# Second attention with units at other slots, compact keys and values, and products without a reader in TensorE's waits

## Chip, cores and metric

The kernel runs on one core of a Trainium2 chip. The metric is device microseconds of one execution. TensorE does the matrix products, VectorE and ScalarE work on its results, POOL (GpSimd) does small elementwise work and issues the indirect DMAs, and SP (SyncE) issues all other DMAs. Before the change the median of three runs was 649.63 us (649.54 to 649.86).

## The reference

Eight batches of 112 rows of 256 numbers go through two layers; each layer is a cross attention to 375 context rows of 128 and a mixture of 8 experts, both with a layer norm in front and the residual added behind.

```python
x = x + _L0_xattn_ref(_layernorm(x), ctx_512, ctx_512, ...)      # one head, 256 wide
x = x + _L0_ffn_ref(_layernorm(x), ...)      # Sinkhorn (20 iterations) over the logits, top 2 of 8, inner size 1024
x = x + _L1_xattn_ref(_layernorm(x), ctx_512, ctx_512, ...)      # 16 heads of 16, softmax(q k / 4) v, then Wo
x = x + _L1_ffn_ref(_layernorm(x), ...)      # softmax router, top 2 of 8, inner size 512
```

An expert is `down(silu(gate(x)) * up(x))`; the two chosen results of a row are added with their weights.

## The kernel before

The work runs in six stages: first attention, first routing, first experts, second attention, second routing, second experts. Every engine has its own program; they meet by semaphores only, and each engine executes in the order of its program.

*Routing.* `routing(lay)` exists on TensorE, ScalarE and VectorE. VectorE picks the two best experts of each row and writes a mask (L1350). TensorE counts the mask (L708) and ranks the rows within their experts (L712 to L717). VectorE makes from that the expert of each of the 21 tiles of 128 slots (`te`, L1363) and one-hot matrices (L1380). TensorE loads the experts' offsets from `te` into registers, four of them (`READ_FIRST`, L725), multiplies the one-hots ("inverse", L729), and loads eight more (`READ_THEN`, L733). The other nine are loaded in `turn_x`, one a tile. From the inverse VectorE makes the gather indices (`gi`, L1386) and POOL issues 21 gathers (L521).

*Pieces.* The keys and values of the second attention depend on the context only and are made during the first routing, in 32 pieces, four to a batch (`piece`, L668 to L681): keys 0 and 1, values 0 and 1, and behind the last of them products that subtract the rounded keys, from which ScalarE makes the low half. TensorE runs three pieces ahead, one behind each of 20 Sinkhorn column sums, five more before the mask's products, and the last four, batch 7's, between rank and inverse. ScalarE rounds them out of the banks (L1019 high keys, L1023 low keys, L1032 and L1035 values) into buffers for two batches that lie at the start of `region`. SP stores them (`kv_out`): the high half twice, the low half once, the values once. Values are stored with each head widened from 16 to 32 columns, of which the 17th is one. A stored quarter of the keys holds a constant that carries the shift of the softmax (`kones`). ScalarE waits for the stores of batch b-2 before it writes the keys of batch b, and for all stores before the experts, because `xThi` and `xTlo` lie on the same memory.

*Experts.* Tiles of 128 slots run in phases, four in the first layer and two in the second, each over 21 tiles: twelve gate and up products of 512 columns (L774), two transposes (L785), six down products (L797). In a first phase `turn_x` also transposes the gathered rows of the next tiles (L743). Weights come in chunks of 768 KB through `stage` (`chunk_in`), and ScalarE and VectorE split them into two halves of 16 bits for the next phase. At the end of the last phase POOL scatters the results (L528) and SP reads them back (`results_in`).

*Second attention.* For each batch 16 heads pass four steps: a score product (L895) whose row maximum VectorE takes (L1526), three transposed products with the shift included (L906), the exponential on ScalarE (L1142), and, a quad of heads at a time, the product with the values (L921). Scores run one batch ahead. Between the heads stand *units*, the small steps of the batches before and after: `xnT1` (transpose the normal rows, L844), `q` (L849), `place0`, `place1` (put the heads in place, L857), `shift0`, `shift1` (L864), `avT` (L868), `cat` (L872), `wo` (output projection, L877), `xnT2` and `logits` (L881). The table `UNITS` names for each slot h of a batch the unit and the distance of its batch, and `BEFORE` those that come before the loop. TensorE takes the units of two slots behind their two heads; ScalarE and VectorE take the reading side one head later. Units use two banks in turn, so each waits for the reader of the one before the last (`taken`). POOL computes the roots of the layer norms and splits the query (`q_parts`).

## Time and profile before

| | |
|---|---|
| median of three runs | 649.63 us |
| the profiled execution | 651.96 us |
| its span in the profile | 650.2 us |
| TensorE busy | 542.6 us, 83% |
| VectorE busy | 423.2 us, 65% |
| ScalarE busy | 316.0 us, 49% |
| POOL busy | 125.8 us, 19% |
| mean DMA rate, bytes moved | 138 GB/s, 89.77 MB |

The page gives each engine's busy time, the span in 40 slices with the clock that TensorE was granted in tenths of full speed, the chain of work that ended last, and the costliest groups of instructions by line. A slice is 16.3 us. PE is TensorE, PEld its weight loads, DVE VectorE, ACT ScalarE, SPq the DMA queue of SP. Busy time of TensorE is longer at the lower clock for the same work, so it is read together with the clock.

### The profile page before, as it was taken

The numbers are of one execution on the slowest core, as the hardware profiler recorded it, in microseconds if no ns is written. First come the engines' busy times: TensorE is split into PE (matmuls) and PEld (weight loads), VectorE is DVE, ScalarE is ACT, GpSimd is POOL, SyncE is SP. The second block draws the span as 40 slices with busy tenths as digits, with TensorE's granted clock in tenths as the row PEclk, the third lists the DMA queues.
The fourth block names the chain that finished last, engine by engine and source line by source line (L and its number), as shares of the span: only waits on it lengthen the run. The fifth ranks groups of instructions, "written<-read, shape, count | busy, mean of one in ns | idle before, by whom it ended". The sixth has DMA issues, their size and how long they took to land.

```text
span 650.2 us, 13170 instructions
## 1 busy us (share of the span) xinstructions
PE 542.6 (83%) x3993; PEld 369.5 (57%) x3993; DVE 423.2 (65%) x1168; ACT 316.0 (49%) x751; POOL 125.8 (19%) x155
## 2 busy tenths in 40 slices
PE   6987688771999999999997499999988449999990
PEld 5865444441666566666664267767766236666650
DVE  3688555550677688788786477788882346774554
ACT  1456454450788555464554035555564017873320
POOL 4111200004700000000466100111100047102440
PEclk9989655575899999999999558999995559999995
DMA  8645543457554344445463932333331226521116
GB/s 233 203 165 168 210 154 131 161 180 247 161 164 139 110 142 150 142 121 172 139 204 122 222 129 66 110 106 104 97 120 29 88 72 195 129 91 35 57 66 186
DMA packets 35933, 89.77 MB, mean 138 GB/s; under 512 B 4584, under 2 KB 23472, under 8 KB 35840
## 3 DMA queue, kind: packets, MB, share of 16 engines
q1 hardware_dynamic: 31840, 77.94, 38.5%
q0 software_dynamic: 4032, 11.02, 5.8%
q8 instruction: 38, 0.62, 0.4%
q14 instruction: 23, 0.19, 0.1%
HBM read 68.10 MB, written 22.38 MB: 139 GB/s over the span
## 4 chain that ended last, share of the span: by engine, by line
PE 65%; DVE 18%; issue 6%; DMA 6%; ACT 3%; POOL 1%; SPq 1%; POOLq 0%; DVEq 0%; ACTq 0%
PE bank L774 25%; PE bank L797 11%; DVE region L1526 6%; PE bank L785 4%; PE bank L921 2%; PE bank L674 2%; DMA region<-normal_rows,gi 2%; PE bank L849 2%; PE bank L743 2%; PE bank L895 1%; DMA keys<-region 1%; PE bank L877 1%; PE bank L906 1%; PE bank L697 1%; PE bank L598 1%
## 5 line engine op out<-in xcount | busy, mean ns | idle before, releaser
L774 PE MATMUL bank<-whi,region 128*128 x504 | 172.8, 385 | 0.0
L1229 DVE SCALAR_TENSOR_TENSOR wlo<-stage,whi 128x768 f16<-128x768 f32 x96 | 91.3, 958 | 17.0 <-ACT whi L969 16.5
L1090 ACT ACTIVATE sg<-bank 128x256 f32<-128x256 f32 x126 | 48.4, 384 | 104.3 <-PE bank L774 103.8
L774 PE MATMUL bank<-wlo,region 128*128 x252 | 97.1, 385 | 0.0
L1422 DVE SCALAR_TENSOR_TENSOR hh<-bank,sg 128x256 f32<-128x256 f32 x126 | 53.2, 423 | 59.8 <-ACT sg L1090 52.6
L528 POOL DMA_INDIRECT token_results<-region,si x42 | 47.9, 1140 | 209.3 <-DVE region L1436 208.4
L969 ACT ACTIVATE whi<-stage 128x768 f16<-128x768 f32 x96 | 80.5, 847 | 0.1
L1142 ACT ACTIVATE region<-bank 125x336 f32<-125x336 f32 x128 | 54.9, 454 | 47.2 <-PE bank L906 45.6
L774 PEld LDWEIGHTS bank<-whi,region 128*128 128x128 f16 x504 | 50.0, 99 | 48.5 <-issue 3.1
L1526 DVE TENSOR_REDUCE region<-bank 112x1 f32<-112x375 f32 x128 | 65.1, 538 | 9.8 <-PE bank L895 9.1
L797 PE MATMUL bank<-whi,hThi 128*128 x252 | 68.8, 273 | 1.0 <-DVE hTlo L1428 0.8
L797 PE MATMUL bank<-whi,hTlo 128*128 x252 | 68.7, 273 | 0.0
L797 PE MATMUL bank<-wlo,hThi 128*128 x252 | 68.7, 273 | 0.0
L521 POOL DMA_INDIRECT region<-normal_rows,gi x42 | 42.2, 1006 | 103.1 <-DVE gi L1386 91.0
L1428 DVE TENSOR_TENSOR hTlo<-bank,hThi 128x256 f16<-128x256 f32 x126 | 52.3, 415 | 2.3 <-ACT hThi L1097 2.3
L785 PE MATMUL bank<-ident,hh 128*128 128x128 f32 x252 | 48.4, 274 | 1.1 <-DVE hh L1422 0.9
L1097 ACT CAST hThi<-bank 128x256 f16<-128x256 f32 x126 | 47.1, 374 | 3.9 <-PE bank L785 3.9
L895 PE MATMUL bank<-wlo,region 64*112 64x375 f16 x128 | 40.9, 390 | 6.6 <-DVE region L1526 6.6
L785 PEld LDWEIGHTS bank<-ident,hh 128*128 128x128 f32 x252 | 34.0, 141 | 19.0 <-DVE hh L1422 2.8
L906 PE MATMUL bank<-region,wlo 64*125 64x112 f16 x384 | 42.3, 246 | 1.0 <-ACT region L1142 1.0
L1436 DVE SCALAR_TENSOR_TENSOR region<-bank,region 128x256 f32<-128x256 f32 x84 | 34.9, 416 | 2.4 <-PE bank L797 2.3
L774 PEld LDWEIGHTS bank<-wlo,region 128*128 128x128 f16 x252 | 25.0, 99 | 17.2 <-issue 0.8
(234 smaller groups left out, 863.2 us busy)
## 6 DMA issues: line engine op xcount, KB each, us to landing
stage<-in_wst SPq DMA_DIRECT2D x48, 768.0 KB, 4.2
values<-region SPq DMA_DIRECT2D x8, 750.0 KB
wlo<-keys SPq DMA_DIRECT2D x8, 750.0 KB, 11.3
region<-values SPq DMA_DIRECT2D x8, 750.0 KB
keys<-region SPq DMA_DIRECT2D x24, 187.5 KB
whi<-token_results SPq DMA_DIRECT2D x16, 224.0 KB, 5.5
normal_rows<-xn SPq DMA_DIRECT2D x2, 896.0 KB, 6.3
normal_rows<-xn SPq DMA_DIRECT2D x8, 224.0 KB, 3.1
```

Of the source, the lines that this page charges most:

```text
L528: pool.indirect_dma_start(out=y_dram, out_offset=bass.IndirectOffsetOnAxis(ap=si[:, s:s + 1], axis=0), in_=yacc[:, s, :], in_offset=None). ...
L774: last = pe.matmul(pb[par][:, :], st[:, s, k, :], mvg[:, w, ds(off + k * 2 * FC, 2 * FC)], start=(n == 0), stop=(n == 3 * KD - 1))
L785: last = pe.transpose(pb[2 + par][:, k * 128:(k + 1) * 128], hh[:, par, k * 128:(k + 1) * 128], ident[:])
L797: last = pe.matmul(pb[4 + par][:, 0:D], st[:, par, k, :], mvg[:, w, ds(off + KD * 2 * FC + k * D, D)], start=(n == 0), stop=(n == 3 * (FC ...
L906: last = pe.matmul(pb[3 + n % 2][0:KC, j * T:(j + 1) * T], kpk[r:r + 64, b % 3, g, j * KC:(j + 1) * KC], qpk[r:r + 64, b % 3, g, :], start ...
L969: nc.scalar.mul(whi[:, c[0], ds(c[1] * EW + half * (EW // 2), EW // 2)], stage[:, v, half * (EW // 2):(half + 1) * (EW // 2)], WSCALE).the ...
L1090: nc.scalar.activation(sg[:, par, :], pb[par][:, 0:FC], ACT.Silu, scale=1.0 / WSCALE).then_inc(S("silu_ready"), 1)
L1142: nc.scalar.activation(eT[:, n % (2 * HP), :], pb[3 + n % 2][0:KC, 0:NKC * T], ACT.Exp, scale=DK ** -0.5).then_inc(S("e_ready"), 1)
L1229: nc.vector.scalar_tensor_tensor(wlo[:, w, at], stage[:, v, half * (EW // 2):(half + 1) * (EW // 2)], WSCALE, whi[:, w, at], ALU.mult, ALU ...
L1422: nc.vector.scalar_tensor_tensor(hh[:, par, :], pb[par][:, FC:2 * FC], 1.0 / WSCALE, sg[:, par, :], ALU.mult, ALU.mult).then_inc(S("h_read ...
L1428: nc.vector.tensor_tensor(hTlo[:, par, :, :].rearrange("p k n -> p (k n)"), pb[2 + par][:, 0:FC], hThi[:, par, :, :].rearrange("p k n -> p ...
L1526: nc.vector.tensor_reduce(amax[:, half, g, at:at + 1], pb[n % 3][0:T, 0:KEYS], AX.X, ALU.max).then_inc(S("max_ready"), 1)
```

## The change

- *First routing.* TensorE runs 26 pieces before the mask's products (it was 28), one between rank and inverse (it was four), and the last five behind the inverse. It loads three registers before the inverse and none behind it; the others are loaded in `turn_x`, ahead of the transposes.
- *Stores.* The high half of the keys is stored once and read twice, in four DMAs a batch. Values are stored without the widening; SP reads them into a buffer behind the gathered results and POOL's new `widen` copies them to 32 columns a head. The filler columns are set once by POOL. The constant quarter of the keys comes straight from its input, in two DMAs behind the first keys.
- *Memory.* The buffers of keys and values lie behind the first six tiles, and ScalarE waits for the stores at tile 6 (`SHARED_FROM`).
- *Weights.* Chunks 8 and 9 are requested behind the stores of batches 1 and 2.
- *Units.* `avT`, `cat`, `q`, `wo`, `shift0` and the others stand at new slots, some in pairs, and `wo` comes ahead of `q`. The second layer norm's last step is one head earlier.
- *Products without a reader.* `fill(n)` issues n products of 512 columns into bank 5, which nobody reads: 15 when the sums are done, 13 when the scatter has landed, 13 when the first result is back, 13 ahead of the second mask, 9 ahead of `te`, and one behind each of six register loads.

```diff
...
-KV_PARTS = 4
+KV_PARTS = 3
...
-READ_FIRST, READ_THEN = 4, 8
...
+FILL_SUMS, FILL_SENT, FILL_RESULT = 15, 13, 13
+FILL_MASK, FILL_RANK = 13, 9
...
+READ_FIRST, READ_THEN = (3, 4), (0, 6)
...
+BEFORE_RANK, BEFORE_INVERSE = 26, 27
...
+SHARED_FROM = 6
...
-UNITS = {0: ("xnT2", -2), 2: ("shift1", 0), 3: ("logits", -2), 4: ("avT", -1), 5: ("xnT1", 2), 7: ("cat", -1),
-         8: ("q", 2), 9: ("wo", -1), 10: ("shift0", 1), 12: ("place0", 2), 14: ("place1", 2)}
+UNITS = {0: (("xnT2", -2),), 2: (("shift1", 0),), 3: (("logits", -2),), 6: (("avT", -1), ("xnT1", 2)), 8: (("cat", -1),),
+         10: (("wo", -1), ("q", 2)), 12: (("shift0", 1), ("place0", 2)), 14: (("place1", 2),)}
...
+def units_here(b, h):
...
+    for name, step in UNITS.get(h, ()):
+        if 0 <= b + step < B and (name, b + step) not in sum(BEFORE.values(), ()):
+            yield name, b + step
...
-        kd_dram = nc.dram_tensor("keys1", [B, 2, 4 * DK, HG * KEYS], F16, kind="Internal").ap()
-        vd_dram = nc.dram_tensor("values1", [B, KC, NKC * HEADS * 2 * DK], F32, kind="Internal").ap()
+        kd_dram = nc.dram_tensor("keys1", [B, 2, 2, DK, HG * KEYS], F16, kind="Internal").ap()
+        vd_dram = nc.dram_tensor("values1", [B, KC, NKC * D], F32, kind="Internal").ap()
...
-        at[0] = 0
+        at[0] = SHARED_FROM * 128
...
-        vst = carve(KC, 2, NKC * HEADS * 2 * DK)
+        assert at[0] <= XT // 2, at
+        at[0] = XT // 2 + SHARED_FROM * 128
+        vst = carve(KC, 2, NKC * D)
+        assert at[0] <= XT, at
...
+        vraw = whi[0:KC, 1, 2 * TOPK * B * D:2 * (TOPK * B * D + NKC * D)].bitcast(F32)
...
             def kv_out(b):
...
-                at = kd_dram[b].rearrange("s (w d) (g k) -> w (d g) s k", w=4, k=KEYS)
+                at = kd_dram[b].rearrange("s w d (g k) -> w (d g) s k", k=KEYS)
...
-                for w in (0, 3):
-                    sp.dma_start(at[w], khi[:, u, :, :]).then_inc(S(f"kv_out{u}"), 16)
+                sp.dma_start(at[0], khi[:, u, :, :]).then_inc(S(f"kv_out{u}"), 16)
...
-                sp.dma_start(kpk[:, u, :, :].rearrange("p g k -> p (g k)"), kd_dram[b].rearrange("s r n -> (s r) n")
-                             ).then_inc(S(f"k_in{u}"), 16)
+                for s in range(2):
+                    low = kpk[64 * s:64 * s + 2 * DK, u, :, :].rearrange("p g k -> p (g k)")
+                    sp.dma_start(low, kd_dram[b, s].rearrange("w d n -> (w d) n")).then_inc(S(f"k_in{u}"), 16)
+                    high = kpk[64 * s + 3 * DK:64 * s + 4 * DK, u, :, :].rearrange("p g k -> p (g k)")
+                    sp.dma_start(high, kd_dram[b, s, 0]).then_inc(S(f"k_in{u}"), 16)
...
             def values_in(b):
...
-                if b >= 2:
-                    sp.wait_ge(S("av_ps"), (b - 1) * QUADS)
-                sp.dma_start(vpk[:, b % 2, :, :].rearrange("p j n -> p (j n)"), vd_dram[b]
-                             ).then_inc(S(f"v_in{b % 2}"), 16)
+                if b:
+                    sp.wait_ge(S("v_sb"), b)
+                sp.dma_start(vraw, vd_dram[b]).then_inc(S("v_in"), 16)
...
-            sp.dma_start(kd_dram.rearrange("b s (w d) n -> w (b s) d n", w=4)[2],
-                         a["kones"].unsqueeze(0).to_broadcast([2 * B, DK, HG * KEYS])).then_inc(S("kones_out"), 16)
...
-            with sp.Fori(E // 2, (PHASES[0] + 1) * E // 2) as i:
+                if b in (1, 2):
+                    chunk_in(E + b - 1, b - 1, E + b - 2)
...
+            with sp.Fori(E // 2 + 1, (PHASES[0] + 1) * E // 2) as i:
...
-            sp.wait_ge(S("kones_out"), 16)
...
+            for s in range(2):
+                sp.dma_start(kpk[64 * s + 2 * DK:64 * s + 3 * DK, :, :, :].rearrange("p u g k -> p u (g k)"),
+                             a["kones"].unsqueeze(1).to_broadcast([DK, 3, HG * KEYS])).then_inc(S("kones_in"), 16)
...
+            def widen(b):
...
+                pool.wait_ge(S("v_in"), 16 * (b + 1))
+                if b >= 2:
+                    pool.wait_ge(S("av_ps"), (b - 1) * QUADS)
+                pool.tensor_copy(vpk[:, b % 2, :, :].rearrange("p j (h w) -> p (j h) w", w=2 * DK)[:, :, 0:DK],
+                                 vraw.rearrange("p (n w) -> p n w", w=DK)).then_inc(S("v_sb"), 1)
...
-                    pool.wait_ge(S("la_ready"), B)
-                    g(pool.memset(vst[:], 0.0))
-                    pool.memset(vst[:].rearrange("p u (n w) -> p u n w", w=2 * DK)[:, :, :, DK], 1.0
-                                ).then_inc(S("vst_ready"), 1)
...
+                    wide = vpk[:].rearrange("p u j (h w) -> p (u j h) w", w=2 * DK)
+                    g(pool.memset(wide[:, :, DK:2 * DK], 0.0))
+                    g(pool.memset(wide[:, :, DK], 1.0))
...
+                    widen(0)
...
+                        if b + 1 < B:
+                            widen(b + 1)
+                        if b + 2 < B:
...
+            def fill(n):
...
+                for _ in range(n):
+                    pe.matmul(pb[5][:, :], whi[:, 0, 0:128], whi[:, 0, 0:512], start=True, stop=True)
...
-                    for n in range(SINK_ITERS + AHEAD, 4 * B - 4):
+                    for n in range(SINK_ITERS + AHEAD, BEFORE_RANK):
...
+                if lay == 1:
+                    fill(FILL_MASK)
...
-                    for n in range(4 * B - 4, 4 * B):
+                    for n in range(BEFORE_RANK, BEFORE_INVERSE):
...
+                if lay == 1:
+                    fill(FILL_RANK)
...
-                for s in range(READ_FIRST):
+                for s in range(READ_FIRST[lay]):
...
-                for s in range(READ_FIRST, READ_FIRST + READ_THEN):
+                if lay == 0:
+                    for n in range(BEFORE_INVERSE, 4 * B):
+                        piece(n)
+                for s in range(READ_FIRST[lay], READ_FIRST[lay] + READ_THEN[lay]):
...
+                    if lay == 1:
+                        fill(1)
...
             def experts(lay):
...
                 def turn_x(s):
+                    at = READ_FIRST[lay] + READ_THEN[lay] + s - 2
+                    if s >= 2 and at < TILES:
+                        pe.reg_load(expert_at[at], te[0:1, at:at + 1])
...
-                    at = READ_FIRST + READ_THEN + s - 2
-                    if s >= 2 and at < TILES:
-                        pe.reg_load(expert_at[at], te[0:1, at:at + 1])
...
-                    pe.wait_ge(S(f"k_in{b % 3}"), 16 * (b // 3 + 1))
+                    pe.wait_ge(S(f"k_in{b % 3}"), 64 * (b // 3 + 1))
+                    if b == 0:
+                        pe.wait_ge(S("kones_in"), 32)
...
-                    pe.wait_ge(S(f"v_in{b % 2}"), 16 * (b // 2 + 1))
+                    pe.wait_ge(S("v_sb"), b + 1)
...
+            pe.wait_ge(S("y_acc"), TILES * PHASES[0])
+            fill(FILL_SUMS)
+            pe.wait_ge(S("sent"), 16 * TILES)
+            fill(FILL_SENT)
+            pe.wait_ge(S("gathered0"), 16)
+            fill(FILL_RESULT)
...
-                        if unit_here(b, h + k):
-                            unit(*unit_here(b, h + k))
+                        for name, of in units_here(b, h + k):
+                            unit(name, of)
...
             def experts(lay):
                 def x_high(s):
...
+                    if lay == 0 and s == SHARED_FROM:
...
+                        for u in range(2):
+                            act.wait_ge(S(f"kv_out{u}"), 16 * KV_PARTS * B // 2)
...
-            for u in range(2):
-                act.wait_ge(S(f"kv_out{u}"), 16 * KV_PARTS * B // 2)
...
-                    if h == 15 and 0 <= b - 1 < B:
+                    if h == 14 and 0 <= b - 1 < B:
...
```

## Rows read from the trace of the kernel before

**Rows 1.** The page, 40 slices: TensorE's granted clock in tenths.

```profile
PEclk9989655575899999999999558999995559999995
```

**Rows 2.** Stretches: busy us of PE, PEld, DVE, ACT, POOL, clock, DMA.

```profile
406.57:421.67 15.10, 13.63 (x211) 10.47 (x211) 12.96 (x38) 8.71 (x22) 2.08 (x4) 1.00 0.35 107
...
364.30:371.00 6.70, 4.57 (x28) 3.77 (x29) 1.42 (x6) 1.07 (x3) 1.49 (x3) 0.50 1.04 229
...
486.90:504.70 17.80, 15.99 (x182) 11.61 (x182) 3.87 (x14) 7.03 (x18) 0.55 (x1) 0.50 0.09 27
504.70:516.90 12.20, 6.59 (x26) 4.19 (x22) 2.94 (x12) 1.47 (x4) 0.55 (x1) 0.50 0.12 27
```

**Rows 3.** Chain of waits at the first routing: start, us, what.

```profile
134.09 9.45 DMA keys<-region
...
145.05 5.53 issue
...
162.55 2.63 PE bank L774 x6
```

**Rows 4.** Gathers of the first routing (L521), issue to landing.

```profile
DMA to landing us min/median/max: 3.0/6.9/8.3
```

**Rows 5.** Register loads (L725), first and second routing: ns min/median/max.

```profile
L725 PEldq TENSOR_LOAD <-te x4: 742/1510/1880, 144.7 to 149.0; - x4
...
L725 PEldq TENSOR_LOAD <-te x4: 301/302/311, 523.0 to 524.1; - x4
```

**Rows 6.** Timeline of the first routing: start, us, instruction, idle before.

```profile
135.22 0.19 DVE L1350 TENSOR_TENSOR msk<-mh 112x64 f16<-112x64 f16 x1
...
136.27 2.65 PE L674 MATMUL bank<-wv,ctT 128*125 128x256 f32 x6
...
139.08 0.53 PE L708 MATMUL bank<-msk,ones 112*112 112x8 f16 x8
...
141.29 1.46 PE L674 MATMUL bank<-wv,ctT 128*125 128x256 f32 x6
...
143.62 1.04 ACT L1019 ACTIVATE region<-bank,bk 128x375 f16<-128x375 f32 x2 [3.35 <-DMA keys<-region]
...
143.74 1.29 DVE L1380 TENSOR_TENSOR region<-iota,low 112x1024 f16<-112x1024 f16 x2
...
145.28 1.07 ACT L1023 ACTIVATE region<-bank,bk 128x375 f16<-128x375 f32 x2
```

**Rows 7.** DMA issues of the page: count, KB each.

```profile
values<-region SPq DMA_DIRECT2D x8, 750.0 KB
...
keys<-region SPq DMA_DIRECT2D x24, 187.5 KB
```

**Rows 8.** Chain of waits, first gate products of the second experts.

```profile
536.07 2.33 PE bank L774 x6
...
538.83 1.29 PE bank L774 x6
```

**Rows 9.** Stretches of one microsecond in the second attention.

```profile
394.00:395.00 1.00, 1.00 (x11) 0.75 (x10) 0.43 (x2) 0.00 (x0) 0.00 (x0) 0.66 0.00 0
485.00:486.00 1.00, 0.43 (x7) 0.40 (x7) 1.00 (x6) 0.15 (x1) 0.00 (x0) 1.00 0.27 93
```

**Rows 10.** Chain of waits, first query of the second attention.

```profile
365.36 2.07 PE bank L849 x8
```

**Rows 11.** Timeline of one full batch around the query.

```profile
436.70 1.15 PE L849 MATMUL bank<-xnT,wq 128*128 128x112 f32 x8
...
437.88 0.39 DVE L1497 TENSOR_TENSOR region<-bank,bq 128x224 f32<-128x224 f32 x1 [1.20 <-PE bank L849]
438.34 0.37 POOL L486 CAST region<-region 128x224 f16<-128x224 f32 x1 [5.35 <-DVE region L1497]
...
439.04 0.55 DVE L1526 TENSOR_REDUCE region<-bank 112x1 f32<-112x375 f32 x1 [0.77 <-PE bank L895]
```

**Rows 12.** Timeline of the second routing, the count.

```profile
520.10 0.91 PE L708 MATMUL bank<-msk,ones 112*112 112x8 f16 x8 [3.31 <-DVE msk L1350]
```

28 lines of the change are left out of this document (7 added, 21 removed).

## The prediction

> **What bounds the kernel now.** I read TensorE's granted clock in the page first [rows 1]. It is at the upper level (2.4 GHz) through both expert stages and the middle of the second attention, and at the lower one (1.2 GHz) in five places: the first routing with the pieces of keys and values, the wait for the first gather, the start of the second attention, its end, and the second routing. The table of stretches [rows 2] then says what an engine does there. A full batch of the second attention takes 15.10 us, TensorE is busy 13.63 of it and VectorE 12.96, so neither is full and the order of work decides. The end of that attention (486.9 to 504.7) is 90% TensorE at the lower clock, and the stretch after it half idle at the lower clock. The chain of waits shows the hole in front of the first experts [rows 3]: a 9.45 us store of keys, and 5.53 us in which TensorE waits for nothing visible; then comes the gather, with up to 8.3 us to landing [rows 4]. The rows of the register loads [rows 5] name these 5.53 us: four loads of expert offsets of 0.74 to 1.88 us each. The expert phases themselves are TensorE without gaps and the diff does not touch them, except where they start.
>
> **1. First routing.** The mask is ready at 135.4, but its count runs at 139.08 [rows 6], because TensorE first works off the pieces up to 27 (values of batch 6, six products in 2.65 us from 136.27). With pieces 26 and 27 behind, the count starts when the keys of batch 6 are through, at 136.3: 2.7 us earlier. VectorE's chain from the count to the second one-hot took 143.74 + 1.29 - 139.08 = 5.95 us, so the one-hots are ready at 142.4. Between rank and inverse stands now one piece (1.3 us) instead of batch 7's four pieces with their 9.45 us store; TensorE is free at about 139.6. Then three register loads instead of four. Their price is the one that I can only bound: 0.30 us each where the DMA is quiet, 1.51 in the middle where it is busy [rows 5], so 0.9 to 4.5 us, and the inverse starts at 142.4 to 144.1. I take 143.3, since stores of batch 5 are still landing then. Before, it started at 145.05 + 5.53 = 150.6 [rows 3]: 7.3 us gained. The Trainium skill (DMA: Bandwidth & Descriptors, Latency and other measured facts) gives such a load a floor of about 600 ns; the trace goes below it at 302 ns and far above it under load. By the page the three would take 1.8 us and the inverse would start at 142.4.
>
> The price is paid behind the inverse: pieces 27 to 31 now stand between it and the first turn of gathered rows. Batch 7's pieces took, without their wait, 2.8 us on TensorE (behind count and rank, to 142.75) and 2.7 us on ScalarE (143.62 to 146.35) [rows 6]; batch 6's last values and low keys add 1.4 us, the 1.07 of the low keys and a copy. From the inverse's end at 144.4 this gives 151.3 at the upper clock and 152.8 at the lower. Beside it the gather is issued at 145.0 (it followed the inverse's start by 1.65 us, the sixteen small products and one conversion) and lands 3.0 to 8.3 us later [rows 4], at 148.0 to 153.3, so most of it is now covered by pieces. The landing should be nearer the short end: keys and values go out as two halves of keys and compact values, 375 + 2 x 187.5 = 750 KB a batch instead of 750 + 3 x 187.5 = 1312 KB [rows 7], and chunks 8 and 9 of the weights, issued right into that gather before, go out among the stores of batches 1 and 2. The eight register loads that stood behind the inverse move into the tiles of the first phase, one a tile; there each has a tile's 1.29 us of gate products [rows 8] and the rest of the tile as cover. Uncovered, a tile would pay at most 0.6 us. I take the first turn at 152.0 and the first product of the experts at 153.4, against 162.55 [rows 3]: **9.0 us**, bounds 7 and 11. ScalarE's wait for the stores moves to tile 6, ten microseconds behind, and costs nothing unless a store takes over 12 us.
>
> **2. Start of the second attention.** 15 + 13 + 13 products of 512 columns fill the waits for the sums, for the scatter and for the first result. At 1.29 / 6 = 0.215 us each [rows 8] that is 3.2, 2.8 and 2.8 us, and TensorE stays at the upper clock until about 363.8; the first transpose comes at 364.3. What follows is thin, though: from 364.3 to 371.0 TensorE was busy 4.57 us at the lower clock [rows 2], which is some 2.5 of 6.7 at the upper, and then the maxima of VectorE set the pace, with one score for each 0.5 us. In this trace the clock fell behind a stretch in which TensorE was busy 0.43 [rows 9]. So I count the first query (2.07 us becomes 1.15 [rows 10, 11]) and a third of a microsecond around it, **1.2 us**, bounds 0.5 and, with the clock up to 394.6, 6.5.
>
> **3. Compact keys and values.** One key load becomes four DMAs, values are widened by POOL, the ones come as two loads behind the first keys. SP is idle most of a batch. POOL's widening is 768 elements a partition; at the cast's 0.37 us for 224 [rows 11] it is 1.3 us a batch, and POOL is busy 2.08 of 15.10 [rows 2]. It waits behind nothing but a root and stands a batch ahead of its reader. The two memsets come before the first result has landed, when POOL has nothing else left. Cost zero; with that cover gone 1.3 us a batch. Six loads now stand ahead of the third batch's results on SP's queue, and those are wanted a whole batch later.
>
> **4. Units at other slots.** In a batch VectorE idles 1.20 us in front of the query and 0.77 us in front of the next maximum [rows 11], both because TensorE runs the query (1.15 us) and the output projection one after the other without a score between. With the projection first VectorE has its two adds to do during the query, so I estimate that 1.2 of the 1.97 us go. Against it, shift0 and place0 now stand together behind values, again without a score, and place0 comes one step behind the query instead of two. TensorE's floor is 13.63 and VectorE's 12.96 [rows 2], so a batch can gain at most 1.5 us. I take half of it, 0.7 us, in the six batches at full load: **4.2 us**, bounds -2 and 9.
>
> **5. Second routing.** 13 products before the mask take 2.8 us at the upper clock, within the 3.31 us of waiting [rows 12], and 5.6 at the lower (2.63 / 6 each [rows 3]), 2.3 too many. The clock is low when they begin, by part 4's end of the attention, and rises under them, as it did under the gate products of the second experts, which went 2.33 and then 1.29 us for six [rows 8]. I expect them to end 1.3 us late, and in return count, rank and inverse at the upper clock (0.9 us less, the count's 0.91 against 0.53 and the same share of the two others) and the first two tiles' gate products at 1.29 instead of some 2.6 and 2.33 us, of which 1.6 us is left behind the gather: **1.2 us** gained, bounds -2.4 (low throughout) and 3.6.
>
> **Sum.** 9.0 + 1.2 + 4.2 + 1.2 = 15.6 us. The profiled execution took 651.96 us with a span of 650.2; its copy after the change would be 636.4. The median of the runs, 649.63, is 2.3 lower, so 634.0.
>
> **Rivals.**
> A, *the clock holds at the end of the attention.* It fell at 486.9 behind a thin stretch, TensorE at 0.43 in one of its microseconds [rows 9]; with projection and shift0 two heads later this thin place is better filled. Then 15.99 us of TensorE shrink by 1.15 / 2.07 to 8.9 with ScalarE at 7.03 beside it, and the stretch after from 6.59 to 3.7 [rows 2]: 9 us more, 625.0. Against it: the last batch has neither scores nor queries of a next one. The Trainium skill (TensorE: Matmul & The Clock Gate, Part 1) says that the default state is throttled and that activity releases it; by that rule alone a filled start and a filled end would stay up and the time would be 625 or below. [...]
> B, *the order gives nothing*: VectorE's idle time moves to shift0 and place0. 638.2. For it: each batch keeps the same products and the same waits in another place.
> C, *the front is bound by the gather or by slow register loads*: landing in 8.3 us and loads of 1.88 us put the first product at 157: 638.
> D, *slower: the clock does not come back in the second attention.* Before, it rose in 394 to 395 [rows 9] behind the third query, which stood at slot 8 with values just ahead. Now that query is at slot 10 and xnT1 shares a slot. A full batch at the lower clock is TensorE's 13.63 times 2.07 / 1.15, about 24 us, 9 more than 15.10. From 1.8 batches at the lower clock the gain is gone; at two the time is 652. Against it: slots 10 to 14 of batch 0 are solid work, and such a stretch raised the clock in [rows 9] and [rows 8].
>
> **Chances.** Forecast 0.50, A 0.20, B 0.15, C 0.11, D 0.04. The range of the forecast alone is 629 to 638. With A and most of B and C inside, 8 in 10 lie between 622 and 641. Faster by over 0.2% (what a measurement of this kernel can tell from no change): 0.95; within 0.2%: 0.01; slower: 0.04.
>
> **What would show it.** The inverse near 143 and the first expert product near 153; register loads in the first routing still above 0.7 us; the granted clock up to about 366, down to some place near 395, and down again near the last batch; the period of a batch at 14.4; TensorE idle before the mask gone. A batch of 15.1, a first product after 157 or a clock low past 410 would make the number wrong.

## The result and the profile after

The changed kernel takes 623.5 us (median of 4 runs, 621.42 to 625.54), the kernel before beside it 649.75 (4 runs, 649.54 to 652.59). The ratio is 0.9586, with a 95% interval of 0.9544 to 0.9628: 26 us faster, where 15.6 were forecast. Here and below, where executions of one kernel lie over 1.5% above its fastest, the ratio leaves them out. The profiled execution is the fastest of the four, 621.42 us with a span of 619.4, against a span of 650.2. So the 30.8 us between the two spans, which are divided up below, are 4.5 more than the 26.3 between the medians. The page of after: its size, TensorE's granted clock in 40 slices, and the bytes moved.

```profile
span 619.4 us, 13325 instructions
PE 539.5 (87%) x4062; PEld 363.3 (59%) x4062; DVE 424.5 (69%) x1168; ACT 316.7 (51%) x751; POOL 129.7 (21%) x163
PEclk9987655587999999999999967999999689999995
DMA packets 33965, 79.59 MB, mean 128 GB/s; under 512 B 4856, under 2 KB 21696, under 8 KB 33904
```

Against [rows 1] the five slices with a 5 in the second half (55899, 5559) are gone; four slices of 6 to 8 are left, and the end of the second attention is at the upper clock but for its last 8 us. Where the 30.8 us between the two profiled spans went, from marks in the two timelines:

| stage (from mark to mark) | before | after | gain |
|---|---|---|---|
| up to the first gate product of the first experts | 162.55 | 151.21 | 11.3 |
| first experts, to the first maximum of the second attention | 208.7 | 207.4 | 1.3 |
| first maximum to the first projection | 36.2 | 33.3 | 2.9 |
| four batches at full load | 60.4 | 55.8 | 4.6 |
| next batch | 13.0 | 13.0 | 0.0 |
| last two batches' projections | 28.9 | 19.6 | 9.3 |
| last projection to the first gate product of the second experts | 23.1 | 24.4 | -1.3 |
| second experts to the end | 117.3 | 114.7 | 2.6 |

The last two lines belong together: the gate products start later but at the upper clock, as shown below.

How far such marks scatter can be read from the other runs. In eight profiled runs in which all work ahead of the first experts is the same (this one and seven of those below), the first gate product came between 150.41 and 152.99 us; and the way from it to the first maximum took 208.1 us with the slots alone, where that part of the kernel is as before, and 207.3 to 208.4 in the runs with all fills and compact stores that change nothing between the two marks. So the 1.3 us of the second line is no more than scatter; the 11.3 of the first is far outside it.

The next lines are the stretches of after, which answer [rows 2] (a full batch, the start, the two last batches' projections, the rest up to the last logits). The columns are the stretch, its length, busy us and instructions of PE, PEld, DVE, ACT and POOL, clock, DMA share, GB/s.

```profile
405.85:419.79 13.94, 13.49 (x210) 10.68 (x211) 13.23 (x39) 8.87 (x23) 2.86 (x5) 1.00 0.24 72
351.74:358.63 6.89, 3.67 (x29) 2.76 (x29) 1.43 (x6) 1.41 (x3) 1.49 (x3) 0.78 1.06 158
460.64:472.15 11.51, 10.32 (x172) 7.72 (x173) 6.36 (x19) 7.46 (x20) 0.55 (x1) 1.00 0.08 22
472.15:480.25 8.10, 5.47 (x76) 3.77 (x77) 2.87 (x11) 3.32 (x9) 0.55 (x1) 0.89 0.11 30
```

The same stretches of before, for the last two: they took 15.94 and 12.94 us.

```profile
480.85:496.79 15.94, 14.17 (x175) 10.55 (x175) 6.54 (x20) 7.68 (x20) 0.55 (x1) 0.69 0.16 50
496.79:509.73 12.94, 9.58 (x87) 6.53 (x83) 2.87 (x11) 3.50 (x9) 0.55 (x1) 0.50 0.06 18
```

A full batch now has VectorE at 95% and TensorE at 97% of 13.94 us. At the end the two batches do the same work (172 and 76 matmuls against 175 and 87 recorded) with clock 1.00 and 0.89 instead of 0.69 and 0.50, and take 9.3 us less. How much of the 9.3 is the clock and how much the new places was not separated.

The timeline of after at the first routing answers [rows 3, 6]: start, us, instruction, idle before it.

```profile
134.13 0.19 DVE L1392 TENSOR_TENSOR msk<-mh 112x64 f16<-112x64 f16 x1
134.37 0.91 PE L737 MATMUL bank<-msk,ones 112*112 112x8 f16 x8
139.41 1.29 DVE L1422 TENSOR_TENSOR region<-iota,low 112x1024 f16<-112x1024 f16 x2
140.16 1.28 PE L760 MATMUL bank<-region 112*128 112x21 f16 x16 [2.14 <-DVE region L1422]
149.73 0.41 PE L782 MATMUL bank<-ident,region 128*128 128x128 f32 x2 [1.18 <-issue]
151.21 0.39 PE L810 MATMUL bank<-whi,region 128*128 x1 [0.44 <-DVE region L1447]
```

The count starts 0.05 us after the mask's end and the inverse waits for nothing but the one-hots. The 9.45 us store of keys and the 5.53 us of register loads are gone from the chain. The three register loads of this stretch (ns, min/median/max) and the gathers of after, against [rows 4, 5]:

```profile
L756 PEldq TENSOR_LOAD <-te x3: 305/315/497, 137.3 to 138.2; - x3
DMA to landing us min/median/max: 2.8/5.2/6.8
```

### The profile page after: what moved, and what is told of

Same layout as the page of the kernel before. It is cut to its first block, busy times and chain, and to the rows that moved or that the text cites. A ratio compares the mean times of both kernels' runs of the same rounds, so it can differ in the third digit from the quotient of the medians.

```text
span 619.4 us, 13325 instructions
## 1 busy us (share of the span) xinstructions
PE 539.5 (87%) x4062; PEld 363.3 (59%) x4062; DVE 424.5 (69%) x1168; ACT 316.7 (51%) x751; POOL 129.7 (21%) x163
## 4 chain that ended last, share of the span: by engine, by line
PE 71%; DVE 14%; issue 5%; DMA 4%; ACT 4%; POOL 1%; SPq 1%; DVEq 0%; POOLq 0%; ACTq 0%
PE bank L810 26%; PE bank L833 12%; PE bank L821 4%; PE bank L959 3%; DVE region L1568 3%; PE bank L933 2%; PE bank L944 2%; PE bank L701 2%; PE bank L913 2%; PE bank L782 2%; DMA wlo<-in_kones 1%; PE bank L724 1%; PE bank L885 1%; PE bank L620 1%; PE bank L893 1%
## 5 line engine op out<-in xcount | busy, mean ns | idle before, releaser
L810 PE MATMUL bank<-whi,region 128*128 x504 | 170.0, 379 | 0.4 <-DVE region L1447 0.4
L810 PE MATMUL bank<-wlo,region 128*128 x252 | 95.6, 379 | 0.0
L944 PE MATMUL bank<-region,wlo 64*125 64x112 f16 x384 | 40.9, 236 | 0.9 <-DVE region L1546 0.8
## 6 DMA issues: line engine op xcount, KB each, us to landing
keys<-region SPq DMA_DIRECT2D x16, 187.5 KB
wlo<-keys SPq DMA_DIRECT2D x16, 187.5 KB, 3.8
```

The costliest lines, as they stand in the source:

```text
L810: last = pe.matmul(pb[par][:, :], st[:, s, k, :], mvg[:, w, ds(off + k * 2 * FC, 2 * FC)], start=(n == 0), stop=(n == 3 * KD - 1))
L944: last = pe.matmul(pb[3 + n % 2][0:KC, j * T:(j + 1) * T], kpk[r:r + 64, b % 3, g, j * KC:(j + 1) * KC], qpk[r:r + 64, b % 3, g, :], start ...
```

## Experiments

**Do the filling products matter?** All fills taken out:

```diff
-FILL_SUMS, FILL_SENT, FILL_RESULT = 15, 13, 13
-FILL_MASK, FILL_RANK = 13, 9
+FILL_SUMS, FILL_SENT, FILL_RESULT = 0, 0, 0
+FILL_MASK, FILL_RANK = 0, 0
...
                     pe.reg_load(expert_at[s], te[0:1, s:s + 1])
-                    if lay == 1:
-                        fill(1)
```

> The changed kernel without any product that has no reader. Theory 1 (the new slots hold the clock at the end of the second attention, the fills are worth little): 2 to 3 us more than the changed kernel's 623.5, about 626, the period of a batch stays at 13.9 us and the granted clock is still up between the last full batch and the output projection of the last one. Theory 2 (the fills are what holds the clock): 8 us or more, 632 or above, with the lower clock in the last two batches as in the kernel before.

Measured: 623.45 us (622.49 to 624.49), ratio 0.962 [0.9562, 0.9678]. The medians show no worth of the fills; theory 1 has the right mechanism, but not even its 2 to 3 us are there. The profiled run shows small pieces that cancel: from the first gate product to the first maximum of the attention 209.5 us instead of 207.4 (the clock does not come up for a while there), the attention from there 127.0 instead of 127.8, from the last logits to the steady third tile of the second experts 22.8 instead of 21.7, as against 22.9 before. The end of the attention keeps the upper clock without any fill:

```profile
PEclk9978655596999999999999657999999569999995
```

**Are the slots the rest?** First the changed kernel with the units at their old slots (the edit below), then the kernel before with the new slots alone (the same table and the same norm step, the other way round):

```diff
-UNITS = {0: (("xnT2", -2),), 2: (("shift1", 0),), 3: (("logits", -2),), 6: (("avT", -1), ("xnT1", 2)), 8: (("cat", -1),),
-         10: (("wo", -1), ("q", 2)), 12: (("shift0", 1), ("place0", 2)), 14: (("place1", 2),)}
+UNITS = {0: (("xnT2", -2),), 2: (("shift1", 0),), 3: (("logits", -2),), 4: (("avT", -1),), 5: (("xnT1", 2),), 7: (("cat", -1),),
+         8: (("q", 2),), 9: (("wo", -1),), 10: (("shift0", 1),), 12: (("place0", 2),), 14: (("place1", 2),)}
...
-                    if h == 14 and 0 <= b - 1 < B:
+                    if h == 15 and 0 <= b - 1 < B:
                         normal(b - 1, 1)
```

> The changed kernel with the units at the slots of the kernel before (query ahead of output projection, avT at 4, xnT1 at 5, and so on), all else as changed. Theory 1: the period of a batch returns from 13.9 to about 15.1 us and the clock falls at the last full batch: 13 to 17 us more, 637 to 640. Theory 2 (fills, compact values and the earlier start did it): at most 5 us more, 628, and the clock at the end stays up.

> The kernel before with only the units at their new slots (and the last norm step one head earlier). Theory 1: 14 us less than 649.7, about 636, with a period of 13.9 to 14.1 us and the clock up at the end of the attention. Theory 2: 3 to 5 us less, 645, because the clock at the end needs the fills ahead of it.

Measured: old slots 641.6 us (635.36 to 643.9), ratio 0.9876 [0.9791, 0.9962]; slots alone 631.99 (631.25 to 632.86), ratio 0.9745 [0.9687, 0.9804]. The slots are worth 18 us in the one direction and 16 in the other, two thirds of the result, and in both directions a little more than theory 1 said (13 to 17, and 14). One full batch with the slots alone:

```profile
417.91:431.61 13.70, 13.25 (x210) 10.59 (x211) 13.00 (x39) 8.79 (x23) 2.08 (x4) 1.00 0.38 113
```

A full batch with the old slots in the changed kernel:

```profile
410.93:426.27 15.34, 13.64 (x213) 10.49 (x211) 13.20 (x38) 8.71 (x22) 2.86 (x5) 1.00 0.26 65
```

So the new slots take 1.40 us off a full batch in both settings (15.10 to 13.70, 15.34 to 13.94), and something else of the change puts 0.24 on it. The end of the attention goes with the slots too: the last two intervals between projections are 11.50 and 8.11 us with the slots alone, 15.94 and 12.94 with the old slots, the same as before. Where the clock falls shows in a short stretch in which VectorE works on the last row maxima of the last batch: in the kernel before, in the changed kernel with old slots, and in the changed kernel (its thinnest such stretch there), one fence each.

```profile
484.00:487.00 3.00, 1.63 (x30) 1.07 (x23) 3.00 (x12) 1.42 (x5) 0.55 (x1) 0.97 0.21 74
```

```profile
473.00:476.00 3.00, 1.63 (x34) 1.07 (x26) 3.00 (x11) 1.43 (x4) 0.55 (x1) 0.98 0.01 3
```

```profile
463.00:466.00 3.00, 2.18 (x43) 1.66 (x43) 2.79 (x10) 1.58 (x4) 0.55 (x1) 1.00 0.00 0
```

With the old slots VectorE is busy all of the 3.00 us and TensorE 1.63; at the end of it the clock falls (0.97 and 0.98 are its first low moments). With the new ones TensorE has 2.18 there and the clock stays up until 478.5, in a stretch in which TensorE was busy 0.22 of 0.70 us:

```profile
478.00:478.70 0.70, 0.22 (x3) 0.00 (x0) 0.41 (x2) 0.00 (x0) 0.00 (x0) 0.83 0.01 3
```

All twelve profiled runs with new slots (one of them, below, with part of them) had 11.5 to 12.0 and 7.9 to 8.8 us for these two intervals, whatever the time at which they came there (from 460 to 482 us); both runs with old slots had 15.94 and 12.94. So that the slots decide it is shown. That they do so because the thin place lets the clock fall is the reading of these rows and is not shown: no run fills that place alone.

**Do all moved slots count, or one pair?** Turned results, first turn and concatenation back at 4, 5 and 7; the paired projection and query, shift and placing stay:

```diff
-UNITS = {0: (("xnT2", -2),), 2: (("shift1", 0),), 3: (("logits", -2),), 6: (("avT", -1), ("xnT1", 2)), 8: (("cat", -1),),
-         10: (("wo", -1), ("q", 2)), 12: (("shift0", 1), ("place0", 2)), 14: (("place1", 2),)}
+UNITS = {0: (("xnT2", -2),), 2: (("shift1", 0),), 3: (("logits", -2),), 4: (("avT", -1),), 5: (("xnT1", 2),),
+         7: (("cat", -1),), 10: (("wo", -1), ("q", 2)), 12: (("shift0", 1), ("place0", 2)), 14: (("place1", 2),)}
```

> The changed kernel, but the turned results and the first turn of the normal rows are in slots 4 and 5 and the turn of the concatenation in slot 7, as before; the projection, the query, the shift and the placing stay paired in slots 10 and 12. Theory P (what counts is the distance between a unit and the unit that reads it, so each of the moved units gives its share): period between the 13.94 us of all new slots and the 15.34 of all old ones, near 14.6, and the time 630 to 634. Rival Q (one pair alone decides, that of projection and query): 13.9 to 14.1 and a time within 2 us of 623.5. Rival R (the moved turns alone decide): 15.1 to 15.4, 638 to 642.

Measured: 628.45 us (627.18 to 631.91), ratio 0.9698 [0.9651, 0.9746], full batch:

```profile
408.94:423.30 14.36, 13.45 (x213) 10.54 (x210) 13.32 (x39) 8.49 (x23) 2.86 (x5) 1.00 0.29 70
```

The pairs, together with the norm step that stays one head earlier here, give 0.98 of the 1.40 us, the other three moves 0.42, and the two intervals at the end stay short (11.99 and 7.90). Theory P is the right one, with more weight on the pairs than it said: 14.36 instead of 14.6, and a time just below its 630 to 634.

**Does the order of the pieces make the first routing shorter?** Pieces and register loads as before, everything else changed:

```diff
-READ_FIRST, READ_THEN = (3, 4), (0, 6)
+READ_FIRST, READ_THEN = (4, 4), (8, 6)
-BEFORE_RANK, BEFORE_INVERSE = 26, 27
+BEFORE_RANK, BEFORE_INVERSE = 28, 32
```

> The changed kernel with the pieces and register loads of the first routing where they stood before (28 pieces ahead of the mask's products, four between rank and inverse, four loads, then eight); compact stores and everything else as changed. Theory 1 (the order of the pieces on TensorE is what the first routing gained by): the inverse comes 8 us later and the time is 7 to 10 us more, 631 to 633. Rival: the compact stores and the weight chunks asked for earlier had already removed the wait and shortened the loads, so that at most 3 us come back, 626.5.

Measured: 626.07 us (622.91 to 627.75), ratio 0.9664 [0.9603, 0.9724]. The inverse comes 4.4 us later (144.59 instead of 140.16), but the first gate product at 151.69, only 0.5 later: what is done ahead of the inverse need not be done behind it. The 0.5 is less than the scatter of that mark (150.41 to 152.99), and this profiled run is the fastest of its four and had the upper clock from 135 to 145 us, where after had the lower one (1.00 against 0.50). The median is 2.6 us above the changed kernel's, as the rival allowed. So the order is not what brought 11.3 us; it may be worth up to some 3. It does count for the register loads. With the compact stores but in the old place, four of them took this long (ns):

```profile
L756 PEldq TENSOR_LOAD <-te x4: 452/802/1743, 140.5 to 144.1; - x4
```

The inverse stood 3.70 us idle behind them. The compact stores alone don't make these loads quick.

**Is it the bytes that are stored?** The changed kernel with the high keys and the compact values of each batch stored a second time, into memory that nobody reads; then the same with order, register loads and weight chunks undone as well; then with the second copy of the values alone. The edit of the first:

```diff
-KV_PARTS = 3
+KV_PARTS = 5
...
                 sp.dma_start(at[0], khi[:, u, :, :]).then_inc(S(f"kv_out{u}"), 16)
+                sp.dma_start(kx_dram[b].rearrange("s w d (g k) -> w (d g) s k", k=KEYS)[0], khi[:, u, :, :]
+                             ).then_inc(S(f"kv_out{u}"), 16)
...
                 sp.dma_start(vd_dram[b], vst[:, u, :]).then_inc(S(f"kv_out{u}"), 16)
+                sp.dma_start(vx_dram[b], vst[:, u, :]).then_inc(S(f"kv_out{u}"), 16)
```

> The changed kernel, but each batch's high keys and its compact values are stored a second time, into memory that nobody reads, so that a batch stores 1.3 MB again in five stores instead of three. Order of the pieces, register loads and the early weight chunks stay as changed. Theory A (fewer stored bytes let the weight chunks, the stores and the gathers land early): the inverse, at 140.2 us in the changed kernel, and the first gate product, at 151.2, come 5 to 11 us later, the time is 629 to 635. Theory B (the early weight chunks did it, whatever is stored): both within 2 us of the changed kernel, the time 622 to 626. Theory C (order and bytes are each enough by themselves): within 2 us here too, and only a kernel with both undone is late.

> The changed kernel with all that it does ahead of the first experts undone together: pieces 28 and 32 again, four register loads ahead of the inverse and eight behind it, no weight chunk asked for between the stores, and the second copy of the stored keys and values. The slots, the compact reads and the fills stay. Whichever of the three parts did it, the first gate product should be near the 162.5 of the kernel before, and the time 633 to 637. If it is below 156 us, the size and the shape of the stores themselves are not what is undone here, and none of the theories A to C holds.

> The changed kernel, but only the compact values of each batch are stored a second time (375 KB in one more store a batch); the keys are stored once. With both stored twice the first gate product came at 161.7 us in the profiled run instead of 151.2, and the chain ran through stores of keys of 12 to 18 us. Theory (bytes of any kind: two thirds of what was put back are values): first gate product 157 to 161 us, time 627 to 633. Rival (the small rows of the keys' stores set it, 750 bytes each, and a store of wide rows passes beside them): within 2 us of 151.2, time 622 to 626.

| | stored a batch, KB | inverse | first gate product | median us | ratio |
|---|---|---|---|---|---|
| before | 1312 | 150.59 | 162.55 | 649.75 | |
| changed | 750 | 140.16 | 151.21 | 623.5 | 0.9586 |
| values twice | 1125 | 143.42 | 157.5 | 632.57 (630.06 to 638.67) | 0.9729 [0.9677, 0.9781] |
| both twice | 1312 | 148.16 | 161.74 | 629.2 (626.51 and 631.92; two more at 640.47 and 642.89) | 0.9692 [0.9625, 0.976] |
| both twice, order and chunks undone | 1312 | 156.45 | 169.01 | 640.36 (638.57 to 641.76) | 0.9855 [0.9815, 0.9895] |

Marks are from the profiled execution of each. That of "both twice" was the one at 642.89 us, so its marks say nothing of a typical run, and the argument goes by the other two. The cleanest row is "values twice": beside it on the same chip the changed kernel took 623.82 us, 8.8 less, and its first gate product came at 150.9. The chains of waits of "values twice" and of the fully undone kernel, between 120 and 200 us, name the cause, one row of each:

```profile
154.74 16.76 DMA keys<-region
```

```profile
136.79 12.30 DMA keys<-region
```

And ScalarE, which before the change waited once for such a store [rows 6], waits in front of its high keys, and at tile 6 of the experts, where the wait for all stores now stands. "Values twice":

```profile
137.72 1.04 ACT L1065 ACTIVATE region<-bank,bk 128x375 f16<-128x375 f32 x2 [3.62 <-DMA keys<-region]
171.60 0.37 ACT L1121 CAST region<-bank 128x256 f16<-128x256 f32 x1 [2.01 <-DMA keys<-region]
```

The fully undone kernel:

```profile
127.90 0.57 ACT L1066 ACTIVATE region<-bank,bk 128x375 f16<-128x375 f32 x1 [2.27 <-DMA keys<-region]
138.96 1.04 ACT L1066 ACTIVATE region<-bank,bk 128x375 f16<-128x375 f32 x2 [4.79 <-DMA keys<-region]
149.18 1.04 ACT L1066 ACTIVATE region<-bank,bk 128x375 f16<-128x375 f32 x2 [7.50 <-DMA keys<-region]
```

The gather slows too. With the values twice TensorE waits 4.84 us for gathered rows right in front of the first gate product, where after waited 0.19:

```profile
157.02 0.69 PE L784 MATMUL bank<-ident,region 128*128 128x128 f32 x2 [4.84 <-DMA region<-normal_rows,gi]
```

Of the three theories A holds in its direction: copies of values alone, with order, register loads and early weight chunks as changed, bring back 6.3 us of the first gate product and 8.8 us of the time. Copies of keys alone were not run. The register loads ahead of the inverse are slow in both kernels (ns; fully undone, then values twice):

```profile
L759 PEldq TENSOR_LOAD <-te x4: 1086/1468/1937, 150.3 to 154.5; - x4
```

```profile
L758 PEldq TENSOR_LOAD <-te x3: 717/1577/1671, 139.3 to 142.7; - x3
```

So they took 0.3 to 0.5 us only where the stores are compact and the loads stand ahead of the last pieces; either alone leaves them slow.

Theory C was not quite wrong either: with the bytes back, undoing order, loads and chunks costs another 11 us or so of the time (629.2, from two runs 5 us apart, to 640.36), with compact stores undoing order and loads costs 2.6. The order is an insurance against slow stores that the compact stores leave nearly without a claim. How much of the 11 the weight chunks have was not tried by itself.

The number of bytes isn't the whole of it. The fully undone kernel was expected near the old 162.5 and 633 to 637 us; it came at 169.01 and 640.36, 6.5 us later than the kernel before with the same 1312 KB a batch and the same order. It stores them in five transfers instead of four, and the stored rows have another shape. The values twice, with 1125 KB, had a store of 16.76 us in their chain, the kernel before, with 1312, one of 9.45. Which of these differences does it stays open, and so does how the 11.3 us divide.

**Where do 0.24 us a batch come from?** POOL's copy moved behind the query's parts:

```diff
                         if b + 2 < B:
                             root1(b + 2, 0)
-                        if b + 1 < B:
-                            widen(b + 1)
-                        if b + 2 < B:
                             q_parts(b + 2)
+                        if b + 1 < B:
+                            widen(b + 1)
```

> The changed kernel, but POOL widens the values of batch b+1 behind the query's parts of batch b+2 instead of ahead of them, so that the 0.82 us copy no longer lies beside VectorE's normal step of 0.64 us. Theory (the copy slows VectorE's step, 0.41 us in the kernel with the slots alone): the period of a full batch goes from 13.94 to 13.7 us and the time down by 1 to 2 us. Rival (the copy is without effect, and the period is set by something else in the changed kernel): period 13.9 to 14.0, same time within 1 us. Third: the widened values now come late for their first product: the period goes up.

Measured: the period is 13.71 and the normal step is short again, but the time is 623.81 us (622.67 to 625.83), ratio 0.9619 [0.958, 0.9659]. The timeline of after has the copy beside VectorE's step:

```profile
443.59 0.82 POOL L506 COPY region<-whi 125x768 f32<-125x768 f32 x1
443.92 0.64 DVE L1525 TENSOR_SCALAR xnb<-x,mv,rstd 112x256 f32<-112x256 f32 x1
```

and that of this experiment apart from it:

```profile
436.72 0.82 POOL L506 COPY region<-whi 125x768 f32<-125x768 f32 x1
443.38 0.40 DVE L1524 TENSOR_SCALAR xnb<-x,mv,rstd 112x256 f32<-112x256 f32 x1
```

The theory is right about the step and the period; the expected 1 to 2 us less didn't come. In the profiled runs the last projection is 0.8 us earlier (479.46 against 480.25), less than what two medians of four runs can tell.

**A version made of these.** Widening late, no fills in the second routing, and the constant rows of the keys written by ScalarE instead of loaded, because the chain of after has this load at the start of the attention:

```profile
348.85 9.08 DMA wlo<-in_kones
```

The changed kernel ran beside it once more.

```diff
...
-            for s in range(2):
-                sp.dma_start(kpk[64 * s + 2 * DK:64 * s + 3 * DK, :, :, :].rearrange("p u g k -> p u (g k)"),
-                             a["kones"].unsqueeze(1).to_broadcast([DK, 3, HG * KEYS])).then_inc(S("kones_in"), 16)
...
             experts(0)
+            act.wait_ge(S("y_acc"), TILES * PHASES[0])
+            for s in range(2):
+                p = 64 * s + 2 * DK
+                nc.scalar.mul(kpk[p:p + DK, :, :, :].rearrange("p u g k -> p (u g k)"),
+                              ident[p:p + DK, p:p + 1].to_broadcast([DK, 3 * HG * KEYS]), SHIFT
+                              ).then_inc(S("kones_in"), 1)
```

> A version made from what the runs showed: the changed kernel with the widening behind the query's parts (period 13.7), the constant rows of the keys written by ScalarE, idle from 340.6 to 352.2 us, instead of loaded (two loads of 8.4 us that the first scores waited 1.1 us for), and no fills in the second routing (there they ended 2.0 us behind the mask), those at the start of the attention kept. Theory (each of the three gives back what the traces showed beside it): first maximum 357 to 358 us, last logits near 484, first gate product of the second experts 501 to 503, and 1.5 to 4 us less than the changed kernel beside it. Rival (these waits are taken over by others and by the clock): within 1 us of the changed kernel. Other side: ScalarE's writes or the late widening hold up the first scores or products: 1 to 3 us more.

> The changed kernel once more, unaltered, as the partner of the version beside it on the same chip. Both theories: 622 to 625, first gate product 151 to 152 us, period 13.94. What it tells is the spread of the clock: if its profiled run has another gate product in the second experts than 504.7, the difference is what the clock's transitions alone make of the same program.

Measured: 629.68 us (626.66 to 632.16), ratio 0.9655 [0.9628, 0.9682], against 623.82 (621.15 to 625.19), ratio 0.9568 [0.954, 0.9596], for the changed kernel: almost 6 us slower, beyond even the expectation's other side of 1 to 3. I had not priced the writes. The chain:

```profile
344.66 7.70 ACT wlo L1153
352.39 7.70 ACT wlo L1153
360.11 0.35 ACT xnT L1163
```

9000 elements on 16 partitions take ScalarE 7.70 us, twice, and the turned rows that were ready at 354.5 wait until 360.1. Mended: ScalarE writes only the first buffer (3000 elements), the rest is loaded later.

```diff
...
+                nc.scalar.mul(kpk[p:p + DK, 0, :, :].rearrange("p g k -> p (g k)"),
+                              ident[p:p + DK, p:p + 1].to_broadcast([DK, HG * KEYS]), SHIFT
...
             keys_in(1)
+            for s in range(2):
+                sp.dma_start(kpk[64 * s + 2 * DK:64 * s + 3 * DK, 1:3, :, :].rearrange("p u g k -> p u (g k)"),
+                             a["kones"].unsqueeze(1).to_broadcast([DK, 2, HG * KEYS])).then_inc(S("kones_in"), 16)
```

> The last version, mended: ScalarE's two writes of the keys' constant rows took 7.71 us each for 9000 elements (15.42 us together) and held up its first copy of turned rows from 354.5 to 360.1 us. Now it writes the rows of the first of the three buffers alone (3000 elements, about 2.6 us each by that row, 5.1 us in its 11.6 us of idleness), and the rows of the other two are loaded behind the keys of batch 1. Widening behind the query's parts and no fills in the second routing, as before. Theory: first maximum 1.1 us earlier than in the changed kernel (357.5 against 358.6), period 13.7, last logits near 484, first gate product of the second experts near 502, median 620.5 to 622.5, ratio to the kernel before 0.951 to 0.955. Rival (what comes earlier is given back by the clock at the end of the attention or in the second experts): the same 623 to 624.5 as the changed kernel, ratio 0.956 to 0.959. Other side: the second loads delay the results of batches 4 to 7 or the scores of batch 1, over 624.5.

Measured: 623.26 us (621.01 to 624.55), ratio 0.9587 [0.9553, 0.9621]: the changed kernel's time, so the rival. In its profiled run the way from the last sums of the experts to the first maximum is 0.7 us shorter than after's, from there to the last logits 0.8, and on to the first gate product 1.2. The run had lost 1.7 us by the first gate product of the first experts, on instructions that the two kernels share, and took 1.4 longer in the second experts (116.2 us), where the changed kernel itself has 114.7 and 117.0 in its two profiled runs. Such differences are as large as what was to be found. No version here beats the changed kernel measurably.

## Why the prediction held, step by step

The time, 623.5, lies in the range of 622 to 641, near its low end, and 10.5 below the forecast of 634.0. The forecast's own case, 629 to 638, doesn't hold it. It is the time of rival A (625.0), which had 0.20: the range was right because it took A in, not because the central sum was.

- *First routing, 9.0 forecast, 11.3 found, bounds 7 and 11.* The first product came at 151.2, not 153.4. The marks were right in their order, the reason mostly wrong. The count came at 134.37, not 136.3, since the mask was ready 1.1 us earlier than before and no piece stood in its way; the inverse came at 140.2, not 143.3. I gave the gain to the order of the pieces and to one register load less, and took the register loads as still slow ("above 0.7 us"). They took 0.31 to 0.50 us and cost nothing; the inverse waited only for the one-hots. The order alone is worth 0 to 3 us of the time. The step that named the smaller stores had the mechanism, but I used it only for the gather's landing. It also removed the 9.45 us store, and together with the new place of the loads their 5.53 us.
- *ScalarE's wait at tile 6*: free in the changed kernel as said. With the values twice it cost 2.01 us, behind a store of 16.8 us, which fits the condition "over 12 us".
- *Start of the attention, 1.2 forecast.* 1.3 found from gate product to first maximum, which is no more than scatter, and it has parts that I didn't see. The clock stayed up to 355.6, four microseconds behind the first transpose, which gave the query 1.15 us as forecast [rows 11]; then the scores waited for the load of constant rows, 9.08 us, which I had placed "behind the first keys" at no cost. It took about 1.1 us back.
- *Compact values, 0 forecast, bound 1.3 a batch*: 0.24 us a batch, not through lateness but through VectorE, whose step beside POOL's copy takes 0.64 instead of 0.41 us. The Trainium skill (GPSIMD Engine Reference, Key points) says that POOL shares its SBUF interfaces with VectorE, with contention where VectorE's instruction is in a 2-port mode or has two SBUF inputs. These two numbers show the longer step beside the copy; whether this step is of such a kind no run shows. The rule would have spoken against my zero.
- *Slots, 4.2 forecast as 0.7 for each of six batches.* The mechanism (VectorE's two gaps of 1.20 and 0.77 us close) was right: in a full batch of after VectorE waits 0.3 us for the projection and 0.2 for a score, together 0.5 of the former 1.97. The size was off: the slots gave 1.40 us a batch, not 0.7 (1.16 with the compact values against them). Both the 1.2 from the waits and the cap of 1.5 from TensorE's 13.63 were near it; the halving had no row behind it. Nor was 13.63 a floor: with the slots alone TensorE shows 13.25 us for the same products. Four full batches and the start gave 7.5.
- *Rival A, 9 us more, 0.20.* It happened, at the place that it named, with 9.3 us. The thin stretch did fill up (1.63 to 2.18 of 3.00 us). My argument against it, that the last batch has no scores of a next one, holds only for the last 8 us: the clock fell at 478.5 and cost the rest little. The row to weigh was that stretch, not the average of the end. That the clock is what made the 9.3 us, as A has it, fits the two clocks, but was not separated from the new places. The rule of the Trainium skill (TensorE: Matmul & The Clock Gate, Part 1) beside it, that activity releases the clock, pointed to this case, but I read it with the fills in mind, and the first experiment has the end at the upper clock without them. Taken alone the rule doesn't fit the trace of before: TensorE was busy 15.99 of 17.80 us from 486.9 on, at the lower clock [rows 2].
- *Second routing, 1.2 forecast.* From the last logits to the steady third tile of the second experts it took 22.93 us before and 21.68 after: 1.25. The fills ended 2.0 us behind the mask (1.3 forecast) and the first two tiles' products took 1.43 and 1.29 us instead of 2.56 and 2.33 [rows 8]. But a later version without these fills needed 21.87, since the clock happened to come back early, and the first experiment 22.81; the gain isn't surely theirs.
- Rivals B, C and D fell: 1.40 us a batch, a gather that landed in 2.8 us at best and 5.2 in the middle, and a clock back at the upper level well before 405 (1.00 from 380 to 387).

Most of the error is one case, A (9.3 us), and the halved term of the slots (3.3 too little); the first routing adds 2.3. Together that is more than the 10.5 us by which the median missed, because the two spans lie 4.5 us further apart than the medians.

## What to carry to other kernels

While a queue of stores drained here, gathers, other stores and even register loads took longer; before work is reordered around such a stretch, ask how many of its bytes are needed at all. When two engines are each nearly full and wait for each other, the place of small units decides: here moving six of them and one norm step, with the same work, took 9% off the period, and busy times did not mark the floor. And where the clock falls once for good, look at the thin stretch in front of the fall: here one in which TensorE stood idle for 1.4 us was followed by the lower clock through the rest of the attention, and with the new slots the end of it took 9.3 us less.

## What the runs showed of the hardware

- Register loads of TensorE: 0.30 us in quiet (second routing), 0.45 to 1.94 us beside the stores.
- Stores of 187.5 KB of keys stand in the chains with 9.45 us before (1312 KB stored a batch), with 12.30 and 16.76 us where copies were stored beside them (1312 and 1125 KB), and not at all in after (750 KB).
- ScalarE wrote 16 partitions x 9000 elements in 7.70 us, 0.86 ns an element a partition; its copies of 128 partitions x 768 took 0.85 us, 1.1 ns an element. So 16 partitions instead of 128 didn't make long rows quick.
- A load to 2 x 16 partitions (2 x 281 KB) took 9.08 us at the start of the attention.
- VectorE's normal step of 256 elements: 0.41 us alone, 0.64 beside a copy of 768 elements on POOL.
